# Decoder block with two attentions and a ternary feed-forward: 193 products of constants put into TensorE's waits

## The diff under test

A new step `W.warm` issues n products of the constant f16 identity with 512 columns of constants (128x512, f16) into a whole PSUM bank: X2 in the entries of batch 0, X3 in those of batch 7. They wait for no semaphore and raise none, and nothing reads what they write. Of them, 111 stand in the order of TensorE from its first step up to the early steps of S2, 82 from C7.transposed0 to the end. The order of all other steps stays.

```diff
+            def w_warm(b, n):
+
+                for _ in range(n):
+                    mm(X3 if b else X2, ident16, k16[:, 0:512], start=True, stop=True)
-                W=dict(totals=w_totals))
+                W=dict(totals=w_totals, warm=w_warm))
 # order of PE, the start (old steps unchanged between them)
+W0.warm28 S0.transpose_x0 W0.warm3 S0.qkv0 S0.qkv1 S0.qkv2 S0.qkv3 S0.qkv4 W0.warm6 S0.transpose0 W0.warm4
+S0.transpose1 S0.qkv5 W0.warm1 S0.transpose2 W0.warm4 S0.scores0 S0.scores1 W0.warm2 S0.transpose3 W0.warm7 S0.scores2
+S0.transpose4 S0.scores3 W0.warm3 S0.scores4 S0.scores5 W0.warm8 S0.transpose5 W0.warm4 W0.totals0 W0.warm2 K0.proj_k0
+S0.transpose_p0 W0.warm2 S0.transpose_p1 W0.warm4 S0.pv0 K0.proj_v0 W0.warm4 S0.transpose_p2 S0.scores6 W0.warm1
+S0.transpose_p3 S0.scores7 W0.warm3 S0.pv1 W0.warm6 S1.transpose_x0 S0.transpose_p4 S0.wo0 S0.transpose_p5 S1.qkv0
...
+S1.scores0 K0.spread2 S1.scores1 K0.spread3 S1.scores2 S1.scores3 W0.warm1 K0.scores0 W0.warm3 K0.scores1 W0.warm2
+S1.transpose4 K0.scores2 W0.warm2 K0.scores3 S1.transpose5 S1.scores4 S1.scores5 K0.scores4 S1.transpose_p0 K0.scores5
+S1.transpose_p1 K0.scores6 W0.warm2 K0.scores7 S1.pv0 S1.scores6 S1.transpose_p2 K0.scores8 S1.scores7 S1.transpose_p3
...
 # order of PE, the end
+K7.scores15 C6.pv3 C6.sums0 K7.max_transpose0 C6.share0 C7.transposed0 W7.warm2 C6.wo0 C7.transposed1 W7.warm4
+C7.transposed2 W7.warm2 F6.transpose_x0 C7.transposed3 F6.up_gate0 C7.transposed4 W7.warm4 F6.up_gate1 W7.warm5
+F6.up_gate2 W7.warm5 F6.up_gate3 W7.warm7 F6.down0 W7.warm2 C7.pv0 C7.pv1 W7.warm1 C7.transposed5 W7.warm4
+C7.transposed6 C7.pv2 C7.transposed7 W7.warm4 C7.pv3 W7.warm2 C7.sums0 W7.warm4 C7.share0 W7.warm3 C7.wo0 W7.warm8
+F7.transpose_x0 W7.warm3 F7.up_gate0 W7.warm5 F7.up_gate1 W7.warm5 F7.up_gate2 W7.warm5 F7.up_gate3 W7.warm7 F7.down0
```

More of the change, by code:

```diff
@@ L74 @@
     PE="""
[L75 to L94, removed]
@@ L95 @@
-S3.transpose2 F0.down0 K2.spread2 S3.scores0 C1.transposed4 S3.scores1 K2.spread3 C1.pv0 S3.transpose3 C1.pv1
-K2.scores0 S3.transpose4 S3.scores2 C1.transposed5 S3.scores3 K2.scores1 S3.scores4 S3.transpose5 K2.scores2
+W0.warm28 S0.transpose_x0 W0.warm3 S0.qkv0 S0.qkv1 S0.qkv2 S0.qkv3 S0.qkv4 W0.warm6 S0.transpose0 W0.warm4
+S0.transpose1 S0.qkv5 W0.warm1 S0.transpose2 W0.warm4 S0.scores0 S0.scores1 W0.warm2 S0.transpose3 W0.warm7 S0.scores2
+S0.transpose4 S0.scores3 W0.warm3 S0.scores4 S0.scores5 W0.warm8 S0.transpose5 W0.warm4 W0.totals0 W0.warm2 K0.proj_k0
@@ new lines @@
+S0.transpose_p0 W0.warm2 S0.transpose_p1 W0.warm4 S0.pv0 K0.proj_v0 W0.warm4 S0.transpose_p2 S0.scores6 W0.warm1
+S0.transpose_p3 S0.scores7 W0.warm3 S0.pv1 W0.warm6 S1.transpose_x0 S0.transpose_p4 S0.wo0 S0.transpose_p5 S1.qkv0
+S0.wo1 S0.pv2 S0.transpose_p6 W0.warm2 S0.transpose_p7 S0.wo2 S0.pv3 W0.warm1 S1.transpose0 S0.wo3 S1.transpose1
+S1.qkv1 S1.qkv2 S1.qkv3 K0.proj_q0 S1.qkv4 S1.qkv5 K0.spread0 S1.transpose2 K0.spread1 W0.warm2 S1.transpose3
+S1.scores0 K0.spread2 S1.scores1 K0.spread3 S1.scores2 S1.scores3 W0.warm1 K0.scores0 W0.warm3 K0.scores1 W0.warm2
@@ new lines @@
+S1.transpose4 K0.scores2 W0.warm2 K0.scores3 S1.transpose5 S1.scores4 S1.scores5 K0.scores4 S1.transpose_p0 K0.scores5
+S1.transpose_p1 K0.scores6 W0.warm2 K0.scores7 S1.pv0 S1.scores6 S1.transpose_p2 K0.scores8 S1.scores7 S1.transpose_p3
+K0.scores9 W0.warm2 K0.scores10 S1.pv1 S2.transpose_x0 S1.transpose_p4 K0.scores11 S1.wo0 K0.scores12 S1.transpose_p5
+S2.qkv0 S1.wo1 K0.scores13 S1.transpose_p6 S1.pv2 K0.scores14 W0.warm1 S1.transpose_p7 K0.scores15 S1.wo2 S1.pv3
+K0.max_transpose0 S2.transpose0 W0.warm1 K1.proj_k0 C0.transposed0 S1.wo3 K1.proj_v0 S2.transpose1 C0.transposed1
@@ new lines @@
+S2.qkv1 S2.qkv2 S2.qkv3 K1.proj_q0 C0.transposed2 S2.qkv4 S2.qkv5 K1.spread0 C0.transposed3 S2.transpose2 C0.pv0
+K1.spread1 S2.transpose3 S2.scores0 C0.transposed4 S2.scores1 K1.spread2 C0.pv1 S2.scores2 K1.spread3 C0.transposed5
+S2.scores3 K1.scores0 S2.transpose4 C0.transposed6 C0.pv2 K1.scores1 K1.scores2 S2.transpose5 C0.transposed7
+S2.scores4 K1.scores3 S2.transpose_p0 K1.scores4 C0.pv3 K1.scores5 C0.sums0 K1.scores6 S2.scores5 S2.transpose_p1
+K1.scores7 S2.pv0 S2.transpose_p2 S2.scores6 K1.scores8 C0.share0 S2.scores7 K1.scores9 S2.transpose_p3 C0.wo0
@@ new lines @@
+K1.scores10 S2.pv1 S3.transpose_x0 S2.transpose_p4 K1.scores11 S2.wo0 S2.transpose_p5 K1.scores12 S3.qkv0 S2.wo1
+F0.transpose_x0 K1.scores13 S2.transpose_p6 S2.pv2 K1.scores14 S2.transpose_p7 F0.up_gate0 K1.scores15 S2.pv3 S2.wo2
+S3.transpose0 K1.max_transpose0 F0.up_gate1 S2.wo3 K2.proj_k0 C1.transposed0 S3.transpose1 F0.up_gate2 K2.proj_v0
+S3.qkv1 S3.qkv2 K2.proj_q0 C1.transposed1 F0.up_gate3 S3.qkv3 K2.spread0 C1.transposed2 S3.qkv4 S3.qkv5 K2.spread1
+C1.transposed3 S3.transpose2 F0.down0 K2.spread2 S3.scores0 C1.transposed4 S3.scores1 K2.spread3 C1.pv0 S3.transpose3
@@ L97 @@
+C1.pv1 K2.scores0 S3.transpose4 S3.scores2 C1.transposed5 S3.scores3 K2.scores1 S3.scores4 S3.transpose5 K2.scores2
 C1.transposed6 C1.pv2 K2.scores3 S3.transpose_p0 S3.scores5 K2.scores4 C1.transposed7 S3.transpose_p1 K2.scores5
```

## The program it belongs to

```python
x = x + _L0_attn_ref(_layernorm(x), Wq, bq, Wk, bk, Wv, bv, Wo, bo, key_weights)
x = x + _L0_xattn_ref(_layernorm(x), ctx, mask, wq, bq, wk, bk, wv, bv, wo, bo)
x = x + _L0_ffn_ref(_layernorm(x), W_up, W_gate, W_down)   # silu(up) * gate, ternary weights
```

## Baseline

| | before |
|---|---|
| median of 3 runs | 563.76 us (563.63 to 568.67) |
| the profiled execution: time, span | 565.32 us, 563.5 us |
| TensorE (PE) busy | 475.5 us, 84% of the span, 4146 products |
| VectorE (DVE) busy | 405.8 us, 72% |
| ScalarE (ACT) busy | 356.9 us, 63% |
| GpSimd (POOL) busy | 190.1 us, 34% |
| mean granted TensorE clock | 0.918 of full speed |

### Profiler output for the unedited kernel

How to read it: one execution, slowest core, us unless ns; L and a number is a source line. 1 busy time by engine, 2 the same in 40 slices (tenths; PEclk the granted TensorE clock), 3 DMA queues, 4 the chain that set the end, 5 groups by cost and what they waited for, 6 DMA issues and landing times.

```text
span 563.5 us, 11708 instructions
## 1 busy us (share of the span) xinstructions
PE 475.5 (84%) x4146; PEld 297.3 (53%) x4146; DVE 405.8 (72%) x1259; ACT 356.9 (63%) x959; POOL 190.1 (34%) x184
## 2 busy tenths in 40 slices
PE   0755788689989999999899999998999998865655
PEld 0243455345546765676566656664666565444333
DVE  5897849367969877887788779877887688743032
ACT  3297546474697579756975697579758975441311
POOL 4292235332635054505451544154416330000000
PEclk9986799589999999999999999999999999975755
DMA  8850000000000000000000000000000000000000
GB/s 295 334 200 35 1 1 21 1 2 2 20 2 2 1 11 20 1 2 12 20 1 3 10 20 2 1 11 21 1 2 2 20 2 1 10 1 0 11 0 10
DMA packets 6684, 15.69 MB, mean 28 GB/s; under 512 B 864, under 2 KB 4448, under 8 KB 5984
## 3 DMA queue, kind: packets, MB, share of 16 engines
q1 hardware_dynamic: 5184, 11.73, 5.9%
q10 hardware_dynamic: 1440, 3.17, 1.5%
HBM read 13.85 MB, written 1.05 MB: 26 GB/s over the span
## 4 chain that ended last, share of the span: by engine, by line
PE 65%; issue 12%; DVE 10%; ACT 10%; DMA 1%; POOL 0%; SPq 0%; POOLq 0%; ACTq 0%; DVEq 0%
PE PS L500 10%; PE PS L562 8%; PE PS L550 5%; PE PS L728 5%; PE PS L537 5%; PE PS L633 5%; PE PS L529 4%; ACT ex L1092 4%; PE PS L517 3%; PE PS L677 3%; PE PS L736 3%; PE PS L659 2%; DVE xnm L890 2%; PE PS L612 2%; PE PS L504 2%
## 5 line engine op out<-in xcount | busy, mean ns | idle before, releaser
L890 DVE TENSOR_REDUCE xnm<-PS 128x2 f32<-128x512 f32 x128 | 86.5, 686 | 40.6 <-PE PS L633 39.5
L1197 POOL TENSOR_TENSOR ex<-ex,rinv 128x512 f32<-128x512 f32 x64 | 67.0, 1047 | 108.8 <-DVE rinv L828 108.4
L1092 ACT ACTIVATE ex<-sm,nmax 128x128 f32<-128x128 f32 x256 | 99.6, 397 | 0.0
L1126 ACT ACTIVATE ffw<-PS 128x512 f32<-128x512 f32 x128 | 71.0, 599 | 40.3 <-PE PS L659 30.8
L1184 POOL TENSOR_TENSOR rot<-rot,rot_b 128x512 f32<-128x512 f32 x40 | 54.3, 1359 | 69.4 <-DVE rot_b L804 68.9
L500 PE MATMUL PS<-wqkv,xnT 128*128 128x512 f16 x288 | 71.7, 386 | 1.3 <-DVE xnT L795 0.9
L822 DVE CUSTOM_DVE_ANT_0 sm<-PS,k 128x128 f32<-128x128 f32 x256 | 58.1, 283 | 4.2 <-PE PS L529 3.8
L633 PE MATMUL PS<-kst,qst 32*128 32x256 f16 x256 | 48.9, 281 | 11.6 <-DVE xnm L890 7.2
L1098 ACT COPY pT<-PS 128x512 f32<-128x512 f32 x64 | 37.5, 587 | 25.8 <-PE PS L537 25.5
L1092 ACT ACTIVATION_READ_ACCUMULATOR ex<-sm,nmax 128x1 f32 x256 | 49.8, 195 | 0.0
L562 PE MATMUL PS<-wo,oT 128*128 128x256 f16 x384 | 48.3, 277 | 1.5 <-DVE oT L841 0.9
(11 more groups left out here) (122 smaller groups left out, 834.5 us busy)
## 6 DMA issues: line engine op xcount, KB each, us to landing
ffw<-in_w_qkv SPq DMA_DIRECT2D x6, 512.0 KB, 10.8
ffw<-in_w_o SPq DMA_DIRECT2D x2, 1024.0 KB, 6.4
x_sb<-in_x SPq DMA_DIRECT2D x8, 128.0 KB, 2.3
ffw<-in_w_down SPq DMA_DIRECT2D x1, 1024.0 KB, 4.7
ffw<-in_w_up SPq DMA_DIRECT2D x1, 1024.0 KB, 6.4
ffw<-in_w_gate SPq DMA_DIRECT2D x1, 1024.0 KB, 4.9
ctx_sb<-in_ctx SPq DMA_DIRECT2D x8, 128.0 KB, 2.5
out<-wk SPq DMA_DIRECT2D x8, 128.0 KB, 1.7
```

The costliest lines, as they stand in the source:

```text
L890: v.tensor_reduce(xnm[:, h // XJ, h % XJ, :], banks[h % len(banks)].rearrange("p (m t) -> p m t", m=TB), AX.X, ALU.min).then_inc(sg["xmax" ...
L1092: a.activation(ex[:, g % 2, j, :], sm[:, g % 2, j, :], ACT.Exp, bias=nmax[:, h:h + 1], scale=-1.0, accum_out=ssum[:, h:h + 1]).then_inc(sg ...
L1126: a.activation(xpT[:, h % XBUF].rearrange("p m t -> p (m t)"), (X0, X1)[h % 2], ACT.Exp, scale=-1.0).then_inc(sg["xexp"], 1)
L1197: g_.tensor_tensor(ex[:, g % 2], ex[:, g % 2], r, ALU.mult).then_inc(sg["normed"], 1)
```

## Expected

The last 64 us were taken as bound by one serial chain (product, ScalarE, VectorE, next product), with TensorE at its low clock from about 500 us. 564 - 13 (end) - 4 (start) = 547 us, range 541 to 554 us.

## On the chip

Faster: a run takes 3.2% less time than it did.

| | before | after |
|---|---|---|
| median | 563.76 us (562.50 to 568.67) | 547.84 us (545.89 to 556.45) |
| ratio after : before | | 0.968, 95% interval 0.965 to 0.972 |
| the profiled execution: time, span | 565.32 us, 563.5 us | 556.45 us, 554.7 us |
| TensorE busy | 475.5 us | 508.7 us |
| VectorE, ScalarE, GpSimd busy | 405.8, 356.9, 190.1 us | 405.7, 356.7, 190.0 us |

By the ratio the change is worth 563.76 x (1 - 0.9683) = 17.9 us (15.9 to 19.9); the two medians alone differ by 15.9 us, the lower end of that interval.

The account below looks back on a forecast made before the run.

Parts of the forecast that it names:

- The gain at the end: Final chain in F6, C7's last steps and F7: 31.4 us of products at the low clock, times 0.47, 14.6 us; counted as 13 us.
- the 1.5 us set aside: Taken off the 14.6 us at the end, for a clock that sags in places and for fillers that overhang.
- fit their gaps: At the full clock, five added products take 1.15 us of a 1.48 us gap, seven 1.6 us of 2.37 us.
- The start: Low clock around 40 to 60 us and 100 to 117 us: 4 us counted of about 9 us the clock could give.
- The other side: Clock stays low despite fillers: about 8 us at the end, some 3 us at the start, about 575 us; slower by over 1%: 0.04.

## Afterwards

### Why the prediction was right

The forecast was 547 us and the measured median 547.84 us. The main cause is TensorE's clock: products that nobody reads keep TensorE occupied in its waits, so over the last 50 us the clock stays at 1.00 (2.4 GHz) where it had been 0.50 (1.2 GHz) for most of the time, and the products on the serial path take little more than half their time (one up_gate product group of the feed-forward 1.07 us instead of 1.89 us). It is shown by the trace and by the counter-test: with the same 193 instructions cut to 32 columns, the clock in the last stretch fell to 0.50 as before and the kernel took 564.69 us against 565.44 us, ratio 0.998 (0.995 to 1.002).

**The gain at the end: right.** It was put at 31.4 us of products on the final chain, 47% of which the clock gives back, less 1.5 us: 13 us. With only the products of the last batch the ratio was 0.979 (0.973 to 0.984), 12.0 us; by the trace, from the first step of F6 to the end, 62.1 us became 48.4 us, 13.7 us. Summed over the steps that the forecast counted, the products took 31.3 us before and 17.7 us with the products of the last batch alone: 13.6 us, practically all of the 13.7 us. That is 43% and not 47%, since up_gate fell by 0.82 of 1.89 us and F6.down had not run wholly at the low clock before (3.26 us, F7.down 3.59 us, both 1.92 us after); the 1.5 us set aside for a sagging clock and for added products that overhang were not needed behind the first step of F6. The chain of waits shows what changed and what did not. First before, then with all but the first 28 products (start, us, what; the lines of issue between them are left out):

```profile
549.71 1.90 PE PS L728 x16
...
551.63 0.48 ACT ffw L1142
...
552.14 0.43 DVE ffw L934
...
552.60 0.43 DVE ffw L936
...
553.07 1.90 PE PS L728 x16
```

```profile
530.11 1.08 PE PS L737 x16
...
531.22 0.48 ACT ffw L1151
...
531.72 0.43 DVE ffw L943
...
532.18 0.43 DVE ffw L945
...
532.66 1.08 PE PS L737 x16
```

One round of up_gate went from 553.07 - 549.71 = 3.36 us to 532.66 - 530.11 = 2.55 us. The 1.46 us between two products (ScalarE, VectorE twice, and the left-out lines with 0.11 us of issue) are the same to a hundredth; the 0.81 us all come from the product itself. This is how a gain by the clock looks: shorter products, unchanged waits.

**The fillers, as the added products are called here, fit their gaps: right.** Five were forecast at 1.15 us in a gap of 1.48 us, seven at 1.6 us in 2.37 us. In the changed kernel they show 1.24 and 1.67 us, and 0.40 and 0.86 us of idle time are left behind them, so no awaited result finds TensorE still at a filler in F6 and F7.

**The start: the direction right, the size too small.** The term was 4 us of some 9 us, because the idle time at the branch ahead of K0.scores0 was expected to hold the clock down. With only the products of the start the ratio was 0.987 (0.982 to 0.992), 7.3 us. In the trace of the kernel without the first 28 products the lead over the kernel before is 3.1 us at the start of S1, 4.6 us at S1.qkv0 (70.31 against 65.67 us) and 4.9 us at K0.scores0; it is 7.4 us at the start of S2 and still 7.6 us in F5. So most of it is won ahead of the branch, where the clock had been low in the kernel before and never fell with the fillers (TensorE by stretch, first before, then with them):

```profile
52.00:56.00 4.00, 2.30 (x10) 0.50 0.01 2
```

```profile
52.00:56.00 4.00, 3.48 (x20) 1.00 0.01 2
```

The idle time at the branch is still there (3.4 us), and the clock still falls after it, but it is back by 104 us, where before it was low until past 117 us; from K0.scores0 to the start of S2 that is worth 20.4 - 18.0 = 2.5 us. Of the 9 us that were estimated, the waits for ScalarE, VectorE and loads and the idle time at the branch were allowed to take 5 us; with 7.3 to 7.6 us won, they took less than 2 us.

**Between start and end: a small loss that was not forecast.** The lead shrinks from 7.6 to 6.7 us between F5 and F6. There C6.sums took 1.92 us, with a clock of 0.58 from 486 to 490 us, where before it took 1.06 us at 1.00. The clock fell at about 486 us, ahead of any added product of the last batch; before, it fell only at 500 us. The early products are not needed for it either: with those of the end alone TensorE runs the same instructions as before up to this point, and C6.sums took 1.92 us there too. What moved the fall stays open.

**The sum.** The two halves, 12.0 and 7.3 us, make 19.3 us; the whole gave 17.9 us (15.9 to 19.9) by the ratio. They add up within their intervals, with no sign that one needs the other. That the forecast of 13 + 4 = 17 us came within a microsecond of the whole is in part luck: the end agrees within its interval (13 us beside 12.0, 9.0 to 15.1), the start was put 3.3 us too small, and the whole gave 1.4 us less than its halves, within which the unforecast loss of 0.9 us would find room.

**The other side did not come.** A clock that stays low would have made five products last 2.15 us in a gap of 1.48 us and the time about 575 us. On a small scale it did show behind the branch, until the clock rose at about 104 us: in the kernel without the first 28 products two groups of two fillers took 1.03 us each at the low clock, TensorE had no idle time left from 96 to 104 us, the chain of waits ran through the fillers, and from K0.scores0 to S1.scores4 it took 6.4 us (95.94 to 102.32) where before it took 5.6 us (100.87 to 106.49). So the seven fillers there first cost 0.8 us; the steps from there to the start of S2 then took 3.2 us less than before, nearly all of them at the full clock.

**Not every filler pays.** Without the 28 products ahead of the first step the kernel was as fast, ratio 0.967 (0.961 to 0.972) beside 0.968 (0.965 to 0.972). With them TensorE was idle for 4.1 us before the first transpose, and S0.qkv0 took 2.77 us as before (2.74 us).

### What to carry to other kernels

Where a serial chain of product, other engine, product leaves TensorE idle, read the granted clock of that stretch: if it is the low one, what the clock can give is the time of the products on the chain, times one minus the ratio of the same product's time at the two levels, and long products without reader, fitted into the measured waits, can win it. Check that each group of fillers, at the full clock, is shorter than the wait that it stands in, and that idle time is left behind it. Count the start as well as the end: a lead won early can stay to the end, as it did here from S3 to F5 with TensorE busy over 90% of the time.

### What the runs showed of the hardware that was not expected

The granted clock of the record and the pace of the products disagree at the very start. In the kernel without the first 28 products the window from 16 to 20 us has a granted clock of 1.00, but the chain shows:

```profile
18.61 2.56 PE PS L509 x6
21.17 0.43 PE PS L513
...
23.04 0.22 PE PS L513
```

Six products of 512 columns in 2.56 us are 427 ns each, the bias product of the same shape 0.43 us; a step later it is 0.22 us, though the window from 20 to 24 us has 1.00 as well. So the first step ran at the low level under a record of 1.00: before the first change of the clock in a trace, go by the durations. The Trainium skill, "TensorE: Matmul & The Clock Gate", section "Wait — 56ns, not 53.3ns?", gives 426.7 and 215.7 ns from start to start for 512 columns at the two levels; the trace agrees, with 427 ns and, for the six products that start at 23.09 us and the bias product that follows them at 24.39 us, 217 ns.
